# Attention block: order of score and maximum within a pair of products, place of two memsets and of one group load

**Profile.** The page is one execution under the profiler, slowest core; times in us unless marked ns, Lnnn a source line. Parts: engine busy times, 40 slices in busy tenths (PEclk is TensorE's granted clock), DMA queues, the critical chain, the costliest instruction groups (busy, mean ns, idle before and its releaser), DMA issues. The chain is left out here.

```text
span 2959.2 us, 42542 instructions
## 1 busy us (share of the span) xinstructions
PE 2914.6 (98%) x15120; PEld 1967.6 (66%) x15120; DVE 2146.4 (73%) x3329; ACT 1487.2 (50%) x2716; POOL 2192.7 (74%) x828
## 2 busy tenths in 40 slices
PE   7999999999999999999999999999998999999999
PEld 4888888765555555555555555555547888888887
DVE  5555555598888888888888888888878677766774
ACT  2222222237666666666777666666673333333232
POOL 1554454449999999999999999999954665666663
PEclk9999999999999999999999999999999999999999
DMA  5666666754746464656565656565552323314321
GB/s 175 228 221 227 221 239 232 219 155 104 154 106 153 107 150 109 148 111 143 116 141 118 136 120 134 123 134 122 136 139 71 114 65 106 113 57 113 94 77 43
DMA packets 206427, 404.84 MB, mean 137 GB/s; under 512 B 25944, under 2 KB 60888, under 8 KB 198336
## 3 DMA queue, kind: packets, MB, share of 16 engines
q1 hardware_dynamic: 197344, 337.81, 41.1%
q0 software_dynamic: 8928, 65.02, 10.7%
HBM read 218.18 MB, written 118.55 MB: 114 GB/s over the span
## 5 line engine op out<-in xcount | busy, mean ns | idle before, releaser
L449 DVE TENSOR_REDUCE part_max<-ps_m 128x1 f32<-128x512 f32 x1984 | 1209.6, 682 | 295.9 <-PE ps_m L440 295.9
L1183 POOL TENSOR_TENSOR pairs<-probs 128x2048 f32<-128x2048 f32 x248 | 1157.6, 4681 | 37.6 <-ACT probs L1157 37.6
L1157 ACT ACTIVATE probs<-ps_s 128x512 f32<-128x512 f32 x2012 | 1014.5, 629 | 255.7 <-PE ps_s L1046 239.7
L440 PE MATMUL ps_m<-k_stack,q_stack 128*128 128x512 f32 x1984 | 812.5, 410 | 4.1 <-PEq L489 4.1
L1046 PE MATMUL ps_s<-q_stack,k_stack 128*128 128x512 f32 x2012 | 793.4, 396 | 0.0
L440 PEld LDWEIGHTS ps_m<-k_stack,q_stack 128*128 128x128 f32 x1984 | 373.8, 188 | 261.0 <-DVE part_max L449 154.2
L1059 PE MATMUL ps_o<-probs,v_tiles 128*32 128x512 f32 x4096 | 492.6, 598 | 0.0
L1046 PEld LDWEIGHTS ps_s<-q_stack,k_stack 128*128 128x128 f32 x2012 | 378.1, 188 | 143.9 <-ACT probs L1157 13.7
L1190 POOL TENSOR_TENSOR pairs<-pairs 128x2048 f32<-128x2048 f32 x62 | 284.6, 4590 | 4.8
L1059 PEld LDWEIGHTS ps_o<-probs,v_tiles 128*32 128x32 f32 x4096 | 107.1, 109 | 223.0 <-issue 170.6
L1592 POOL TENSOR_TENSOR gate<-gate,xs 128x512 f32<-128x512 f32 x64 | 84.7, 1325 | 133.2 <-DVE diff L1675 98.9
(11 more groups left out here) (200 smaller groups left out, 4891.3 us busy)
## 6 DMA issues: line engine op xcount, KB each, us to landing
pairs<-pairs POOLq DMA_DIRECT2D x62, 1024.0 KB, 7.9
q_stack<-q_hi_scratch SPq DMA_DIRECT2D x128, 256.0 KB
k_stack<-k_hi_scratch SPq DMA_DIRECT2D x64, 512.0 KB
x_in<-in_x SPq DMA_DIRECT2D x16, 1024.0 KB, 5.7
q_hi_scratch<-st_hi SPq DMA_DIRECT2D x64, 256.0 KB, 2.3
q_lo_scratch<-st_lo SPq DMA_DIRECT2D x64, 256.0 KB, 2.9
k_hi_scratch<-st_hi SPq DMA_DIRECT2D x64, 256.0 KB, 2.4
k_lo_scratch<-st_lo SPq DMA_DIRECT2D x64, 256.0 KB, 2.7
```

The lines of the kernel that those rows point to most:

```text
L440: nc.tensor.matmul(bank[:, :], att["q"][r][:, half, h, q * P:(q + 1) * P], att["k"][r][:, h, kc * CH:(kc + 1) * CH], start=True, stop=True ...
L449: nc.vector.reduce_max(part_max[:, half, j, kc:kc + 1], banks[u % MR][:, :], AX).then_inc(att["m_read"], 1)
L1157: nc.scalar.activation(probs[:, (r * UNITS + u) % PR, x // HG, x % HG, :], bank(n, place(u * UT + x))[:, :], ACT.Exp, scale=SCALE).then_in ...
L1183: nc.gpsimd.tensor_tensor(pairs[:, w, :, :], probs[:, (r * UNITS + u) % PR, 0, :, :], probs[:, (r * UNITS + u) % PR, 1, :, :], ALU.add).th ...
```

**Old kernel.**

| | before |
|---|---|
| median (three runs) | 2961.77 us (2959.68 to 2962.88) |
| profiled execution: time | 2960.96 us |
| profiled execution: span | 2959.2 us |
| TensorE busy | 2914.6 us (98%) |
| GpSimd busy | 2192.7 us (74%) |
| VectorE busy | 2146.4 us (73%) |
| ScalarE busy | 1487.2 us (50%) |
| mean granted clock | 0.995 of full speed |

**Task.**

```python
# x: (8, 1024, 512) f32; 16 heads of 32
def block(x):
    x = x + attn(layernorm(x))
    return x + channel_mix(layernorm(x))

def attn(x):
    ct_q, ct_kv = x @ Wd_q + b, x @ Wd_kv + b              # (8, 1024, 256)
    query = heads(ct_q @ Wu_q + b) + heads(rope(ct_q @ Wq_r + b))
    key = heads(ct_kv @ Wu_k + b) + heads(rope(x @ Wk_r + b))
    value = heads(ct_kv @ Wu_v + b)
    p = softmax(einsum('bhqd,bhkd->bhqk', query, key) / sqrt(528))
    return merge(einsum('bhqk,bhkd->bhqd', p, value)) @ Wo + b

def channel_mix(x):                                        # x_prev: x shifted by one step
    xr, xk = (mu * x + (1 - mu) * x_prev for mu in (mu_r, mu_k))
    return sigmoid(xr @ W_r.T) * (relu(xk @ W_k.T) ** 2 @ W_v.T)
```

**Change tried.** Three edits: (1) in `fold_block` the two memsets of slot 0 move from VectorE to the start of GpSimd's program, with a semaphore of their own; (2) in the last batch of `project_block` the wait for the stores and the load of group 0 move from the head of the batch to the place after the row statistics of its second chunk have been read back; (3) in `attend_block` each pair issues the score before the next group's maximum.

```diff
@@ fold_block
+        rows_set = sem("fold_rows_set")
...
         def _(pool):
             nc.gpsimd.memset(minus_half[:], -0.5).then_inc(half_set, 1)
             pool.wait_ge(half_set, 1)
+            rows_behind_the_stacks(nc.gpsimd, att, 0).then_inc(rows_set, 1)
+            pool.wait_ge(rows_set, 1)
             pool.wait_ge(ln_step, 3)
...
             nc.vector.memset(mv[:, TPC:, :], 0.0)
-            rows_behind_the_stacks(nc.vector, att, 0)
             for c in range(FC):
                 low(c, w["q_lo"][:, c, :], ps_a[c % 2][:, :], w["q_hi"][:, c, :])
@@ project_block, SyncE
             def body(i, last):
-                if last:
-                    for s_ in stored:
-                        sp.wait_ge(s_, 32 * CPB * STORED // RING)
-                    for s_ in v_stored:
-                        sp.wait_ge(s_, 16 * CPB)
-                    load_group(sp, att, grouped, 0, 0)
                 for par in range(CPB):
...
                         if n == STATS_LOADED and not (last and par == CPB - 1):
                             load_stats(c, 1 - par)
+                            if last:
+                                for s_ in stored:
+                                    sp.wait_ge(s_, 32 * CPB * STORED // RING)
+                                for s_ in v_stored:
+                                    sp.wait_ge(s_, 16 * CPB)
+                                load_group(sp, att, grouped, 0, 0)
@@ attend_block, TensorE
                     for x in range(UT):
+                        scores(n, r, u, x)
                         maxima(SPREAD[u][x])
-                        scores(n, r, u, x)
```

**Predicted.** The prediction took TensorE, 98% busy, to bound the span. It summed 2961.8 - 4.8 - 6.6 + 3 = 2953, a little less for the fold's clock: 2952 us, 8 times in 10 within 2945 to 2963.

**After the run.** About level: a run takes 0.28% less time than it did.

| | before | after |
|---|---|---|
| median (11 runs each) | 2962.88 us (2958.67 to 2964.25) | 2953.64 us (2950.55 to 2958.29) |
| ratio after / before | | 0.9972, 95% interval 0.9964 to 0.9979 |
| profiled execution: time | 2960.96 us | 2952.13 us |
| profiled execution: span | 2959.2 us | 2950.3 us |
| TensorE busy | 2914.6 us | 2909.9 us |

The kernel is faster by 9.2 us at the medians, 0.31%. The ratio, taken over all runs and not from the two medians, gives 0.28%, and its interval 0.21 to 0.36%.

What follows compares the result with a forecast made beforehand.

Steps and rivals of the forecast that it cites:

- The fold: In the fold, clears on GpSimd close TensorE's 4.81 us wait: -4.8 us, perhaps 1 us more from a higher clock.
- The last chunk: Ahead of the last projected chunk, TensorE's wait goes, -5.1 us, and its slow restart, about -1.5 us.
- Attention: In rounds after a copy, the last score waits for the fifth exponential: 0.05 us in each of 62 halves, +3 us.
- The rival of 2969 us: In attention rounds with a copy, score stalls also delay the value product: 0.3 us a half, 19 us; chance of slower 0.12.

**Why the time came out as predicted, though two of its three parts did not.**

The prediction said 2952 us and 2953.64 was measured, but that the sum came out is luck: of its 6.6 us of gain at the last projected chunk and its 3 us of loss in attention neither came, which together overstates the gain by 3.6 us, and the fold brought some 2 to 4 us more than the 4.8 it was given. The main cause of the measured gain is the fold: with the two memsets moved from VectorE to GpSimd, and nothing else changed, the kernel took 2952.32 us against 2962.49, ratio 0.9970 (0.9960 to 0.9981), which is the whole of what the full change brought (0.9972). The traces put 6.6 us of it in the fold.

**The fold, predicted -4.8 us and perhaps 1 more: right in mechanism, a little small.** VectorE's two memsets of 3.47 us held the low parts that free the product banks, and TensorE stood 4.81 us. On GpSimd, which had nothing to do until 35.5 us, they end at 7.87 us, and ScalarE takes TensorE's first result only at 11.19. TensorE now has no wait there, and the stage is 6.6 us shorter in the two traces. The 1.8 us beyond the wait itself are the clock: after its wait the old kernel ran its eight products in 5.40 us at a mean granted clock of 0.66 from 20 to 25 us, between the two levels of 1.2 and 2.4 GHz, and without the wait the engine kept 1.00. The same sixteen products took 5.47 and 5.40 us around the wait and 8.94 us without it, 1.9 us less. The prediction had put this at perhaps 1 us. The windows before (20 to 25 us) and after (15 to 20 us) show it. Their columns are the window, its length, the busy time and count of TensorE, its weight loads, VectorE, ScalarE and GpSimd, then the granted clock, the DMA share and GB/s.

```profile
20.00:25.00 5.00, 3.90 (x5) 1.63 (x6) 1.63 (x3) 0.20 (x1) 0.00 (x0) 0.66 1.04 367
```
```profile
15.00:20.00 5.00, 5.00 (x13) 2.16 (x12) 2.08 (x3) 1.58 (x4) 0.00 (x0) 1.00 1.09 268
```

The Trainium skill ("TensorE: Matmul & The Clock Gate", What's actually happening) says that the array's default is the lower clock and that activity releases it; the 0.66 behind the wait of 4.81 us agrees. A gap of an engine that bounds the kernel therefore costs its length and the slow products behind it: 4.8 and 1.8 us here.

**The last chunk, predicted -6.6 us: wrong, it brought nothing.** The step that failed is that TensorE's wait of 5.14 us ahead of the last projected chunk would go once the row statistics were no longer behind the load of group 0. TensorE did wait for the last normalised chunk, and the row statistics were late behind the load of group 0. With the load issued after them GpSimd could begin to normalise 15.7 us earlier (549.61 us instead of 565.29), and the wait stayed: 5.93 us. ScalarE stages results for storing in a ring of four buffers. The stores of the chunk now stood behind the load of group 0, a cast waited 13.08 us for its buffer, and the casts of the next chunk stood behind it in program order. With the move of the load alone the kernel took 2962.10 us (ratio 1.0002, 0.9993 to 1.0011). With the load in the same place, but about 1/32 of its bytes (group 0 is then computed from other data), the wait of the cast fell from 13.46 to 2.10 us and was no longer for a store, TensorE had no wait, and the kernel took 2953.10 us. So the 6.6 us were not too much for the wait, had it gone: this is 9.0 us less than with the full load in the same place. What had to be asked was not who waits for the statistics, but what else passes through the same queues in those microseconds. The Trainium skill ("DMA: Bandwidth & Descriptors", Queues, rings and completion order) says that each DMA engine takes its descriptors in the order of the ring; the store that comes late behind a large load and on time behind a small one agrees.

The old profile held a warning: there ScalarE already waited 8.28 us for a store behind the same load, as this row of its timeline shows. It ended 5.2 us before the late statistics, so it cost nothing; with the statistics early, a wait of the same kind came last.

```profile
560.09 0.69 ACT L684 ACTIVATE st_hi<-ps_p,bk 128x512 fp32r<-128x512 f32 x1 [8.28 <-DMA q_lo_scratch<-st_lo]
```

**Attention, predicted +3 us: no such loss.** With the order alone the kernel took 2960.99 us, ratio 0.9997 (0.9988 to 1.0006); 3 us more would be 1.0010. The prediction charged 0.05 us in each of 62 halves for the last of the eight scores in the round after a copy, which needs the bank that the fifth exponential empties. Two steps of this failed. The first is the place of that score. It was moved forward by 0.34 us, the step from the first product of a round to the second, to 1024.04 us; but in its own pair it changes places with the maximum's product, which stood only 0.23 us ahead of it in the old trace, at 1024.15:

```profile
1024.15 0.40 PE L440 MATMUL ps_m<-k_stack,q_stack 128*128 128x512 f32 x1
```

That is the time at which the fifth exponential ends even if nothing comes forward, so by these rows alone there was nothing to charge. The second is the assumption that the exponentials can hardly begin earlier after a copy. In the old order they began 0.14 us after the end of the copy of the sums, in the new one (copy from 1015.78, 0.59 us, exponentials at 1016.26) the records even overlap by 0.11 us. Counted from the first product of the round they begin at 0.62 us instead of 0.86, so they gain 0.24 of the 0.34 us by which the first score came forward. The last score then starts 3.34 us into the round, 0.20 us behind the end of the fifth exponential at their pace of 0.504 us. That the order of a pair makes no large difference was right: TensorE issues the same 16 products in both. The attention stage is 1.6 us or more shorter in the traces of both kernels with the new order; about 0.8 us of that is a higher granted clock in its first 10 us (0.85 against 0.70 to 0.72), and the rest isn't settled by the times.

**The other side.** The rival of 2969 us, with stalls of 0.3 us in each half, didn't come. With the order alone the interval ends at 1.0006, 2 us, against its 19. In a round after a copy of the sums the value product stands 3.91 us behind the first product of such a round, 0.03 us less than before.

**The sum.** Predicted: -4.8 (and up to 1 for the clock), -6.6, +3. Measured by the single edits at the medians: -10.2, -0.4 and -1.5 us; by the ratios over all runs -8.9, +0.6 and -0.9, each within about 3 us. The size of the fold's gain is so known only roughly: 6.6 us between the traces, 7.0 between the fastest runs, 8.1 between the slowest, with an interval of about 6 to 12. A second slow stretch, told below, comes in some traces of either fold and is a likely part of that spread, which no run isolates.

**What to carry to other kernels.**

Idle time of the engine that bounds the kernel, ended by an engine that was busy with work that anyone could do early, was here the whole gain that the runs resolve. Move such work to an idle engine, and count the slow products behind the gap as well. A large load moved behind one small urgent transfer still stands ahead of whatever is issued next; list every transfer that passes in the time that the load takes, and the buffers that wait for them. When a wait is removed, look in the old trace for the second wait that ended just before it.

**What the runs showed of the hardware.**

TensorE's granted clock fell in the fold while the engine showed no idle time. In the trace with the memsets alone it was 0.68 and 0.63 from 30 to 40 us, during and after products of one column each, and in the trace of the whole change it was 1.00 in the same stretch, with the same instructions. The windows of the two kernels, memsets alone first:

```profile
30.00:35.00 5.00, 5.00 (x33) 5.00 (x33) 3.62 (x10) 0.68 (x2) 0.00 (x0) 0.68 0.01 3
35.00:40.00 5.00, 5.00 (x9) 2.22 (x10) 0.88 (x4) 0.00 (x0) 0.00 (x0) 0.63 0.00 0
```
```profile
30.00:35.00 5.00, 5.00 (x38) 4.28 (x38) 3.65 (x10) 0.68 (x2) 0.00 (x0) 1.00 0.01 3
35.00:40.00 5.00, 4.83 (x18) 2.27 (x16) 2.86 (x15) 1.21 (x3) 0.00 (x0) 1.00 0.00 2
```

It costs 3.3 us (50.88 against 47.58 us to the first projection). The four traces with the old fold scatter alike: where the clock was 1.00 from 40 to 45 us, behind the same products of one column, the projections begin at 54.17 us; with 0.66, 0.66 and 0.50 there they begin at 55.60, 55.70 and 57.44. Why it falls in one execution and not in the next is not shown. Runs of one kernel spread over 4 to 8 us, and a single trace can be 3 us off for this reason alone. GpSimd and VectorE set 32 rows of 4,096 values at almost the same pace, 3.51 and 3.47 us.
